# Causal cross-attention: P V placed directly behind the scores, other PSUM banks and orders, and zeros of the last steps counted by TensorE

## The edit

On TensorE P V of step m - 1 comes directly behind the scores of m, then k (even) or v (odd) into `Bk` where it was `A`, then the spread of the maximum into `A` where it was `Bk` (steps 1 to 13), then q (even) or the rows of O and the output product (odd). The transposes of the attention to columns move from the even step to the end of the odd one before. VectorE does the zero test of odd steps 3 to 13 in two halves, the second of them in the next step. The scores of the last two steps no longer go through the running "and": VectorE turns each into ones and zeros in place, and TensorE counts these too, so 18 count matmuls stand where 6 stood, 6 of them between other work of the tail.

```diff
@@ -78,6 +78,7 @@
...
         s_copy = two("s_copy", [P, SW], BF16)
+        s_last = sb("s_last", [P, SW], BF16)
         all_nonzero = sb("all_nonzero", [P, SW], BF16)
...
@@ -103,7 +104,17 @@
...
         O_ps = [Bk[:, 0:S], A[:, 0:S]]
-        max_ps = Bk[:, 0:P]
+        def max_ps(m):
+            return A[:, 0:P] if 0 < m < M - 2 else Bk[:, 0:P]
+        HALVED = tuple(range(3, M - 2, 2))
+        HALF = SW // 2
+        def zeros(m):
+            return m + 1 + sum(k <= m for k in HALVED)
...
@@ -565,9 +576,12 @@
...
                     pe.wait_ge(s_k0, 2)
-                after(pe, s_oa, m)
+                if 0 < m < M - 2:
+                    pe.wait_ge(s_ob, m)
+                else:
+                    after(pe, s_oa, m)
                 pe.wait_ge(s_max, m + 1)
-                nc.tensor.transpose(max_ps, gmax_p[m % 2][:, 0:1].broadcast_to([P, P]), ident[:, :]).then_inc(s_tr, 1)
+                nc.tensor.transpose(max_ps(m), gmax_p[m % 2][:, 0:1].broadcast_to([P, P]), ident[:, :]).then_inc(s_tr, 1)
...
@@ -583,6 +597,20 @@
...
                 last.then_inc(s_pv, 1)
+            def pv_both(n, o):
+                step = n // 2
+                pe.wait_ge(s_tri, 3 * step + (3 if n % 2 else 1))
+                pv_early(n, o)
+                if n % 2 == 0:
+                    pe.wait_ge(s_tri, 3 * step + 2)
+                pv_late(n, o)
+            def count_ones(a, parts, first=False, final=False):
+                for k in parts:
+                    last = nc.tensor.matmul(count_ps, one_col[:, :], a[:, k * 512:(k + 1) * 512],
+                                            start=first and k == parts[0], stop=final and k == parts[-1])
+                return last
...
@@ -652,76 +680,61 @@
...
-                if j == 0 and has(b - 2):
-                    attn_to_columns(b - 2, Bk)
-                if j == 0 and b < L:
-                    if m == 2:
-                        pe.wait_ge(s_v, 2)
-                    else:
-                        pe.wait_ge(s_ob, m - 1)
-                    after(pe, s_yx, b - 2)
-                    project_k(b + 1, A)
-                elif m == 1:
-                    pe.wait_ge(s_q, 2)
-                    project_k(1, A)
-                elif b < L:
-                    pe.wait_ge(s_q, 2 * (b + 1))
-                    project_v(b + 1, A)
                 pe.wait_ge(s_v, (m - 1) // 2 + 1)
-                pe.wait_ge(s_tri, 3 * m)
                 if m == 1:
                     pe.wait_ge(s_bias, 1)
+                elif j == 1:
+                    pe.wait_ge(s_attn, (b - 1) * T + 1)
+                else:
+                    after(pe, s_aTc, b - 1)
+                pv_both(2 * m - 2, O_ps[0])
+                if j == 1:
+                    pe.wait_ge(s_q, 2 * (b + 1))
+                elif m == 2:
+                    pe.wait_ge(s_v, 2)
+                else:
+                    after(pe, s_yx, b - 2)
+                pv_both(2 * m - 1, O_ps[1])
+                pe.wait_ge(s_oa, m)
+                if m == 1:
+                    project_k(1, Bk)
+                    spread_max(m)
+                    pe.wait_ge(s_bias, m + 1)
+                    project_v(1, A)
                 elif j == 0:
-                    after(pe, s_aTc, b - 1)
-                    pe.wait_ge(s_bias, m)
+                    project_k(b + 1, Bk)
+                    spread_max(m)
+                    pe.wait_ge(s_bias, m + 1)
+                    project_q(b + 1, A)
+                    pe.wait_ge(s_k, b + 1)
+                    o_to_rows(b - 1, 0, Bk)
                 else:
-                    pe.wait_ge(s_attn, (b - 1) * T + 1)
-                pv_early(2 * m - 2, O_ps[0])
-                pv_late(2 * m - 2, O_ps[0])
-                if j == 0:
-                    pe.wait_ge(s_k, b + 1)
-                elif m == 1:
-                    pe.wait_ge(s_k, 1)
-                else:
+                    project_v(b + 1, Bk)
+                    spread_max(m)
                     pe.wait_ge(s_v, b + 2)
-                pv_early(2 * m - 1, O_ps[1])
-                pv_late(2 * m - 1, O_ps[1])
-                spread_max(m)
-                pe.wait_ge(s_ob, m)
-                if m == 1:
-                    project_v(1, A)
-                else:
-                    if j == 0:
-                        project_q(b + 1, A)
-                    elif has(b - 2):
+                    o_to_rows(b - 1, 1, Bk)
+                    pe.wait_ge(s_bias, m + 1)
+                    if has(b - 2):
                         if b == 2:
...
                         keep_warm(A, 6)
-                    if has(b - 1):
-                        pe.wait_ge(s_bias, m + 1)
-                        o_to_rows(b - 1, j, Bk)
+                    attn_to_columns(b - 1, Bk)
             m = M - 2
             scores(m)
+            pe.wait_ge(s_v, L)
+            pe.wait_ge(s_aTc, L - 1)
+            pv_both(2 * m - 2, O_ps[0])
             pe.wait_ge(s_yx, L - 2)
-            attn_to_columns(L - 2, A)
-            pe.wait_ge(s_v, L)
-            pe.wait_ge(s_tri, 3 * m)
-            pv_early(2 * m - 2, O_ps[0])
-            pv_late(2 * m - 2, O_ps[0])
-            pe.wait_ge(s_aTc, L - 1)
-            pv_early(2 * m - 1, O_ps[1])
-            pv_late(2 * m - 1, O_ps[1])
+            pv_both(2 * m - 1, O_ps[1])
             pe.wait_ge(s_ob, m)
...
             y_part(A[:, 0:E], attnT, 0, 1, False).then_inc(s_y, 1)
+            y_part(A[:, E:2 * E], attnT, 1, 0, True)
             spread_max(m)
-            y_part(A[:, E:2 * E], attnT, 1, 0, True)
             y_part(A[:, E:2 * E], attnT, 1, 1, False).then_inc(s_y, 1)
...
@@ -757,31 +767,35 @@
...
             pv_early(N - 2, last_O[0])
+            pe.wait_ge(s_last_aTc, 1)
+            pe.wait_ge(s_last_zero, 1)
+            count_ones(s_copy[(M - 2) % 2], (0,), first=True)
             pe.wait_ge(s_tri, 3 * M - 1)
...
             pv_early(N - 1, last_O[1])
+            count_ones(s_copy[(M - 2) % 2], (1,))
             pe.wait_ge(s_tri, 3 * M)
...
             last_rows(3, 1, last_t[1]).then_inc(s_last_tr, 1)
-            pe.wait_ge(s_last_aTc, 1)
             residual_part(last_y[0], L, 0)
             y_part(last_y[0], last_attnT, 0, 0, False)
+            count_ones(s_copy[(M - 2) % 2], (2, 3))
             pe.wait_ge(s_last_attn, 2)
...
             residual_part(last_y[1], L, 1)
+            count_ones(s_copy[(M - 2) % 2], (4, 5))
             pe.wait_ge(s_last_aTc, 2)
...
             y_part(last_y[1], last_attnT, 1, 1, False).then_inc(s_y, 1)
-            pe.wait_ge(s_last_zero, 4)
-            for k in range(SW // 512):
-                last = nc.tensor.matmul(count_ps, one_col[:, :], all_nonzero[:, k * 512:(k + 1) * 512],
-                                        start=(k == 0), stop=(k == SW // 512 - 1))
-            last.then_inc(s_count, 1)
+            pe.wait_ge(s_last_zero, 2)
+            count_ones(all_nonzero, range(6))
+            pe.wait_ge(s_last_zero, 3)
+            count_ones(s_last, range(6), final=True).then_inc(s_count, 1)
             pe.wait_ge(s_ok, 6)
...
@@ -861,29 +875,28 @@
...
                     continue
-                if b == L:
-                    take_attn(L - 2 + j, A)
-                elif j == 0 and has(b - 2):
-                    take_attn(b - 2, Bk)
+                if m == M - 1:
+                    take_attn(L - 1, A)
                 if j == 1 and b < L and has(b - 3):
                     normalise(b - 3)
-                if b < L:
-                    if j == 0:
-                        take_k(b + 1, A)
-                    elif m == 1:
-                        take_k(1, A)
-                    else:
-                        take_v(b + 1, A)
                 take_o(2 * m - 2, O_ps[0], s_oa)
                 take_o(2 * m - 1, O_ps[1], s_ob)
+                if m == 1:
+                    take_k(1, Bk)
+                elif b < L and j == 0:
+                    take_k(b + 1, Bk)
+                elif b < L:
+                    take_v(b + 1, Bk)
                 if b == L:
...
                     take_v(1, A)
-                if j == 0 and b < L:
+                elif j == 0 and b < L:
                     take_q(b + 1, A)
+                elif b < L:
+                    take_attn(b - 1, Bk)
             act.wait_ge(s_last_aT, 1)
...
@@ -910,20 +923,22 @@
...
                 dve.wait_ge(s_s, m + 1)
-                after(dve, s_zero, m - 1)
+                if 1 < m < M - 1:
+                    dve.wait_ge(s_zero, zeros(m - 2))
                 after(dve, s_tr, m - 1)
-                nc.vector.tensor_scalar(s_copy[m % 2][:, :], s_ps[:, :, :].rearrange("p a n -> p (a n)"), SCALE, None,
-                                        ALU.mult, ALU.max, accum_out=gmax_p[m % 2][:, :]).then_inc(s_max, 1)
+                nc.vector.tensor_scalar((s_last if m == M - 1 else s_copy[m % 2])[:, :], s_ps[:, :, :].rearrange("p a n -> p (a n)"),
```

(69 more changed lines are left out.)

## What the kernel has to compute

```python
def layer(q, k, v, mask_pad, Wq, Wk, Wv, Wo, bo, gamma, beta):   # q = x, k = v = ctx: 8 x 256 x 256, 16 heads of 16
    qh = (q @ Wq.T).reshape(B, S, H, dh).transpose(0, 2, 1, 3)
    kh = (k @ Wk.T).reshape(B, S, H, dh).transpose(0, 2, 1, 3)
    vh = (v @ Wv.T).reshape(B, S, H, dh).transpose(0, 2, 1, 3)
    scores = einsum("bhqd,bhkd->bhqk", qh, kh) / sqrt(dh)
    scores = where(mask_pad == 0, NEG, scores)
    scores = tril(scores)
    scores = where(scores == 0, NEG, scores)
    attw = softmax(scores, axis=-1)
    out = einsum("bhqk,bhkd->bhqd", attw, vh).transpose(0, 2, 1, 3).reshape(B, S, E)
    return layer_norm(out @ Wo.T + bo + q, gamma, beta)
```

## Where the time went without the edit

| | |
|---|---|
| median of 3 runs | 160.55 us (159.67 to 160.71) |
| the profiled execution: its own time, its span | 161.16 us, 159.7 us |
| busy share of the span | TensorE 91%, VectorE 76%, ScalarE 58%, GpSimd 54% |
| TensorE's granted clock | 0.993 of full speed |

### Its profile

The page is one execution under the profiler, slowest core; times in us unless marked ns, Lnnn a source line. Parts: engine busy times, 40 slices in busy tenths (PEclk is TensorE's granted clock), DMA queues, the critical chain, the costliest instruction groups (busy, mean ns, idle before and its releaser), DMA issues.

```text
span 159.7 us, 3305 instructions
## 1 busy us (share of the span) xinstructions
PE 145.5 (91%) x1249; PEld 96.2 (60%) x1249; DVE 121.3 (76%) x185; ACT 92.0 (58%) x125; POOL 86.0 (54%) x131
## 2 busy tenths in 40 slices
PE   7998999999999998999999999999999988889980
PEld 7666655565666666665656566666666656456430
DVE  6248483858887779958985899677976888997992
ACT  3215756493739481786559573868288646668420
POOL 5000506250443227586748744874757577895983
PEclk9999999999999999999999999999999999999997
DMA  5698000420023000601050012301020100010013
GB/s 154 192 290 225 28 4 0 137 64 0 0 66 135 0 2 3 200 0 47 25 174 23 4 66 68 129 4 66 0 70 0 66 2 0 4 68 0 4 66 133
DMA packets 8528, 10.05 MB, mean 63 GB/s; under 512 B 696, under 2 KB 6208, under 8 KB 8512
## 3 DMA queue, kind: packets, MB, share of 16 engines
q1 hardware_dynamic: 7968, 9.58, 19.1%
q10 hardware_dynamic: 544, 0.26, 0.6%
HBM read 7.74 MB, written 2.10 MB: 62 GB/s over the span
## 4 chain that ended last, share of the span: by engine, by line
PE 68%; DVE 14%; ACT 8%; POOL 4%; issue 3%; DVEq 0%; ACTq 0%; POOLq 0%
PE m_ps L507 19%; PE m_ps L576 10%; PE m_ps L525 9%; PE s_ps L535 8%; PE m_ps L604 6%; PE m_ps L583 4%; PE s_ps L541 4%; ACT prob L824 4%; ACT o_sb L831 3%; DVE y L999 3%; DVE stats L1004 3%; PE m_ps L596 2%; PE s_ps L628 2%; DVE s_copy L915 2%; DVE attn L979 2%
## 5 line engine op out<-in xcount | busy, mean ns | idle before, releaser
L390 POOL TENSOR_SCALAR_AFFINE_SELECT prob<-prob 128x512 f32<-128x512 f32 (+1 forms) x48 | 36.6, 790 | 54.6 <-ACT prob L824 54.6
L915 DVE TENSOR_SCALAR_CACHE_REDUCE s_copy<-s_ps 128x3072 bf16<-128x3072 f32 x16 | 53.7, 3354 | 13.3 <-PE s_ps L535 13.3
L824 ACT ACTIVATE prob<-s_ps,bias 128x2048 f32<-128x2048 f32 (+1 forms) x32 | 47.6, 1538 | 5.0 <-DVE bias L921 5.0
L535 PE MATMUL s_ps<-qz,kT_b 32*128 32x256 f32 (+1 forms) x192 | 31.8, 480 | 1.1 <-DVE kT_b L1024 0.6
L926 DVE TENSOR_TENSOR all_nonzero<-s_copy,all_nonzero 128x3072 bf16<-128x3072 bf16 x14 | 24.5, 1748 | 0.0
L535 PEld LDWEIGHTS s_ps<-qz,kT_b 32*128 32x128 f32 x192 | 15.4, 183 | 12.7 <-ACT prob L824 8.2
L541 PE MATMUL s_ps<-qz,kT_b 32*128 32x256 f32 x128 | 22.5, 426 | 0.1
L576 PE MATMUL m_ps<-prob,v 128*32 128x256 f32 x240 | 19.2, 391 | 0.0
L507 PE MATMUL m_ps<-xT_b,wq 128*128 128x256 f32 x64 | 17.0, 408 | 1.9 <-ACT o_sb L831 1.2
L831 ACT COPY o_sb<-m_ps 128x256 f32<-128x256 f32 x30 | 11.2, 372 | 9.1 <-PE m_ps L583 9.1
L525 PE MATMUL m_ps<-wv,cT_b 128*128 128x256 f32 x64 | 15.9, 392 | 0.4 <-ACT o_sb L831 0.2
(11 more groups left out here) (109 smaller groups left out, 196.9 us busy)
## 6 DMA issues: line engine op xcount, KB each, us to landing
xT_b<-in_xT_dram SPq DMA_DIRECT2D x8, 256.0 KB, 3.0
cT_b<-in_cT_dram SPq DMA_DIRECT2D x8, 256.0 KB, 3.6
x_b<-in_x_dram SPq DMA_DIRECT2D x8, 256.0 KB, 2.7
out_dram<-z SPq DMA_DIRECT2D x6, 256.0 KB, 2.2
wv<-in_WvT_dram SPq DMA_DIRECT2D x1, 256.0 KB, 2.9
wo<-in_WoT_dram SPq DMA_DIRECT2D x1, 256.0 KB, 4.2
out_dram<-y SPq DMA_DIRECT2D x2, 128.0 KB, 1.7
out_dram<-z SPq DMA_DIRECT2D x2, 128.0 KB, 1.8
```

The costliest lines, as they stand in the source:

```text
L390: pool.affine_select(out=diag, in_=diag, compare_op=ALU.is_ge, fill=0.0, base=0, pattern=[[0, n] for n in free] + [[1, P]], channel_multip ...
L535: return nc.tensor.matmul(s_ps[:, EARLY_BANK[strip], at:at + (heads.stop - heads.start) * S], kT_b[p][rows, j, 0:P], qz[p][rows, j, heads, ...
L824: nc.scalar.activation(prob[m % 2][:, part], s_ps[:, :, :].rearrange("p a n -> p (a n)")[:, part], ACT.Exp, bias=bias[m % 2][:, :], scale= ...
L915: nc.vector.tensor_scalar(s_copy[m % 2][:, :], s_ps[:, :, :].rearrange("p a n -> p (a n)"), SCALE, None, ALU.mult, ALU.max, accum_out=gmax ...
```

## Expected

The prediction took TensorE to bound the middle of the kernel. It summed 160.55 + 1.7 + 0.2 - 1.05 + 1.25 = 162.65 us, rounded down to 162.5 for unseen slack, range 160.2 to 164.2 us.

## On the chip

The kernel now needs 1.3% more time.

The kernel after the change takes 162.36 us (162.13 to 162.61) against 160.56 us before; the ratio is 1.0131, with a 95% interval of 1.0102 to 1.016. The profiled execution took 162.61 us, with a span of 161.1 us. TensorE is busy 90% of the span instead of 91%, at a granted clock of 0.996, so the clock plays no part.

A forecast was written before the change was run, and what follows sets the result against it.

The forecast's parts named there:

- the sum over steps 1 to 13: Middle steps: about +1.7 us over five pairs, 17.54 against 17.20 us each, and about 0.2 us from steps 1 to 3.
- the relief near the end: VectorE, late near the end, loses 1.1 us of zero marks: -0.85 us at the last score maximum, -0.2 in step 14.
- the price of the counts between other work: Tail: count products slipped between P V and y cost 0.2 us.
- The wait that is removed: Middle steps: TensorE's 0.45 us wait per step for ScalarE's copy of O goes, as k or v fills Bk meanwhile.
- The waits that come instead: Middle steps, from the scores' end: q waits for the bias, to 4.26 us; rows of O for v's copy, to 4.22.
- The lengths of the steps: Middle steps: even 8.57 us, odd 8.97, together 17.54 against 17.20.
- The six more counts at the end: Tail: twelve count products stand where six took 1.46 us; +1.05 us to the last stores after slack.
- The way to the other side: Middle steps: shorter scores, both steps at the loop's 8.40 us, 158.8 us in all; faster by over 1% got 0.17.

## Review

### Why the prediction was right

The prediction said 162.5 us and slower; 162.36 us was measured, 1.3% above before. Its account of which waits set the middle steps held. Three of its sizes were off: the sum over steps 1 to 13, the relief near the end, and the price of the counts between other work. They largely cancelled, and that the number came so close is luck.

**The main cause.** TensorE waits more in each pair of steps, and the chain that ends the kernel holds six more count matmuls. In a pair the idle time that the trace shows on TensorE's matmuls from P V to the next scores was 0.24 + 0.15 = 0.39 us before, for ScalarE's copy of O. After the change it is 0.22 + 0.38 + 0.39 = 0.99 us: for the row maximum and for the bias in the even step, for the copy of v in the odd one. Of these 0.60 us 0.31 come back, since the work behind the scores starts 1.87 us after their start in both steps, and 2.10 and 1.95 us before; a pair is 0.32 us longer. With the changes to the steps alone, the time from the first scores of step 1 to the last store grows by 1.41 us; with the new count and zero test at the end alone by 1.09 us (1.29 to the last scaling of the output rows); with both by 1.81 us (2.01 to the last scaling), since step 14 gets 0.64 us shorter only when both are there. The measured medians differ by 1.80 us.

**The wait that is removed.** Before, in both kinds of step, the product behind the spread started 1.35 us behind the second group of P V (81.96 to 83.31, 90.29 to 91.64), and it waited for ScalarE's copy of O:

```profile
83.31 1.99 PE L507 MATMUL m_ps<-xT_b,wq 128*128 128x256 f32 x8 [0.24 <-ACT o_sb L831]
...
91.64 1.99 PE L604 MATMUL m_ps<-wo,attnT 128*128 128x256 f32 x8 [0.15 <-ACT o_sb L831]
```

After, k starts 0.77 us and v 0.78 us behind that group (79.30 to 80.07, 88.07 to 88.85). So the wait goes, as predicted. The prediction gave 0.45 us for it in each step; from the start of the spread to the next product it was 0.45 us in the odd step and 0.56 in the even one.

**The waits that come instead.** The prediction had them from when each bank comes free, and that step was right. In an even step the spread of the maximum now lies in the bank that q will fill, so q waits for VectorE to read it. The trace after the change shows it: the spread at 82.28, after 0.22 us of idle time for the maximum, q at 82.96, with 0.38 us of idle time put down to the bias. In an odd step v lies in the bank that the rows of O will fill, and they wait 0.39 us for ScalarE's copy of it. Both waits follow from a bank that one engine fills while another has still to read it. The Trainium skill, in "PSUM — Partial Sum Buffer", section "PSUM bank collisions raise a hardware error", says that TensorE may not write a bank while another engine reads it in the same quadrant, even at other columns. No run here let them meet; the waits in the trace are what it costs to keep them apart.

Two runs show that these waits set the steps. With only the first half of v copied, which took 0.37 us instead of 0.59, the odd steps went from 8.96 to 8.75 us and the even ones stayed at 8.56. With the bias made 0.20 us later by a second reduction in front of it, the even steps from step 6 on went from 8.56 to 8.75 or 8.76 us and no odd step from the fifth on grew by more than 0.01 us; from the ninth on the odd ones fell by 0.11, which was not foreseen and fits P V waiting less for GpSimd's last triangle. If the loop from one set of scores through maximum, bias and exponential to the next had set them, both kinds would have moved in the second run and neither in the first.

**The lengths of the steps.** Predicted were 8.57 us for an even step and 8.97 for an odd one; measured 8.56 and 8.96, against 8.87 to 8.89 and 8.33 before. A pair takes 17.52 us instead of 17.20. Inside both steps the agreement is partly luck. P V starts 1.87 us behind the start of the scores, where 1.95 was assumed, but q and the rows of O start 4.33 us behind P V (78.63 to 82.96, 87.19 to 91.52), where 4.26 and 4.22 were assumed. In the odd step P V takes 88.85 - 87.19 = 1.66 us there instead of the 1.53 assumed, since its second group starts 0.88 us behind the first, just behind GpSimd's last triangle, and the output product took 1.73 us where 1.83 was assumed.

**Steps 1 to 13 together, mis-sized.** Predicted +1.9 us, measured 112.85 - 111.49 = +1.36. The prediction gave 0.2 us to steps 1 to 3 and took five equal pairs of 0.34, from one that it had looked at. Steps 1 to 3 grew by 0.24 and four of the pairs by 0.30 to 0.32 each, but the pair of steps 6 and 7 went from 17.64 to 17.52 us, since step 6 was longer than the others before the change, 9.31 us. The long step is of the kernel itself, as it was there again (9.30 us) with the steps untouched and only the end changed. In the trace before the change VectorE's first sum of output product and residual starts at 59.34, 0.5 us after the product is done, where it is 0.14 in the pair shown; what held it up there was not found out.

**VectorE's relief near the end, mis-sized.** Predicted -0.85 us behind the scores of step 15 and -0.2 in step 14. The first was right: between these scores and the last six products with the attention it was -0.87, as seen once the six counts between other work were taken out (14.80 us before, 13.93 then). Step 14 was mis-sized, -0.64 us. There the spread of the maximum starts 5.52 us behind the scores, and 6.11 us with either half of the change alone: with the steps alone VectorE is late, with the end alone P V is, which then stands behind the attention transposes. Together the relief was -1.51 us.

**The counts between other work, mis-sized the other way.** Predicted was +0.2 us for these six count matmuls; with them taken out the stretch was 0.87 us shorter. The two pairs in front of the last transposes and of the last products took longer than the idle time they were to fill: the copy of the attention ended at 151.93 and the products started at 152.41, behind two counts that began at 151.89. The Trainium skill says, in "TensorE: Matmul & The Clock Gate", section "The mechanism", that matmuls start and end strictly in program order; by that the counts must hold the products up, and the trace agrees.

**The six more counts at the end, right.** Predicted was +1.05 us to the last stores, after slack. Without the last six the last scaling starts 1.30 us sooner and the last store 1.10 us sooner. The slack is there: before the change the last store waits for GpSimd's rows, 1.09 us behind the start of the last scaling, and after it follows in 0.89 us.

The sum up to the last store was 1.36 - 1.51 + 0.87 + 1.09 = 1.81 us, where 1.9 - 1.05 + 0.2 + 1.05 = 2.1 had been predicted.

**The way to the other side.** The prediction's strongest rival, 158.8 us, needed scores that run shorter where the exponential is long done, so that every step falls to the 8.40 us of the loop from one set of scores through maximum, bias and exponential to the next. After the change the scores of step 7 start at 85.32 and P V follows at 87.19, 1.87 us later, and the even step's at 76.76 and 78.63, the same 1.87. Before they took 1.95 us in an odd step. They got 0.08 us shorter, and that was all.

### What to carry to other kernels

When a product is moved to another bank so that it needn't wait, write down for each bank who reads it last before the next product can write there: a wait removed in one place came back here as two, 0.38 us for the bias and 0.39 us for the copy of v, and both could be priced from the timeline before. Work slipped into the queue of a busy engine "while it waits" is free only if it ends before the wait does; here six small matmuls took 0.87 us from the path, just what the relief of another engine had given. Look at every step before multiplying one of them by their number: one of 9.31 us among others of 8.87 hid here until all were listed. And follow a loss to the last store: of 1.29 us at the last scaling 1.09 were left there.

### What the runs showed of the hardware

- Turning 3072 bf16 scores per partition into ones and zeros in place took VectorE 1.16 to 1.32 us, where the "and" of two such tiles took 1.75 us.
- A second reduction of the same 128 columns made the bias late by 0.20 us, although each is recorded with 0.28 or 0.29 us.
- A chain of six count matmuls of 512 bf16 columns is recorded with 1.46 us but holds the queue for 155.19 - 153.90 = 1.29 us when another six follow, and that was the cost up to the last scaling of the rows.
- Eight traces of kernels with the same beginning had their first scores of step 1 between 15.61 and 16.95 us; so differences under a per cent are better read between two fixed points of a trace than from whole times.
